# The attention mix as three single-pass products of high and low parts, with a second exponential per chunk

### What does this kernel compute?

```python
xn = layernorm(x)
q, k, v = xn @ Wq.T, xn @ Wk.T, xn @ Wv.T
score = softmax(q @ k.T, axis=-1) / sqrt(128)
x = x + score @ v                       # the mix; by linearity (score @ xn) @ Wv.T
xn2 = layernorm(x)
scores = softmax(xn2 @ w_router + b_router)
e, prob = argmax(scores), max(scores)
x = x + prob * (relu(xn2 @ w1[e] + b1[e]) @ w2[e] + b2[e])
```

### What does the change do?

The mix of a chunk becomes three single-pass float32r products: high part of `xn` times high part of the exponentials, low part of `xn` times high part, high part of `xn` times low part. ScalarE takes each chunk's exponential twice from PSUM, once rounded to float32r (`probs_hi`) and once in float32 (`probs`); VectorE or GpSimd subtracts the two to `probs_lo`. GpSimd splits each group's normalised rows into two parts (`split_rows`). `xn` and the exponentials sit in rings of three, the low parts in a ring of four. The orders of all engines are written anew: the low product of a chunk follows one or two chunks later, the scatter of rows runs one group later on GpSimd, and 9 instead of 10 expert blocks run before the tail, 3 instead of 4 of them under the last but one group. The core of the diff (ScalarE's and VectorE's orders follow the same pattern and are left out):

```diff
-    EARLY = 10
-    BESIDE = 4
+    EARLY = 9
+    BESIDE = 3
+    XN_RING, P_RING, LOW_RING = 3, 3, 4
...
-        xn = sb("xn", [P, GROUPS * T, D])
+        xn = sb("xn", [P, XN_RING * T, D])
+        xn_hl = sb("xn_hl", [P, 2, 2 * KC, D], F32R)
         keysT = sb("keysT", [P, 2, B * N], F32R)
...
-        probsT = sb("probsT", [P, KC, G])
+        probs = sb("probs", [P, P_RING, G])
+        probs_hi = sb("probs_hi", [P, P_RING, G], F32R)
+        probs_lo = sb("probs_lo", [P, LOW_RING, G], F32R)
...
+        def low_by_dve(n):
+            if n < KC:
+                return n not in (4, 6)
+            if n >= KC * LAST:
+                return n - KC * LAST not in (2, 4)
+            return n % KC in (0, 3, 5, 7)
...
+            def split_rows(k):
+                if k == 0:
+                    pool.wait_ge(ones_column, 1)
+                pool.wait_ge(xn_act, rows_by_act(k))
+                pool.wait_ge(xn_dve, 2 * min(k + 1, 2))
+                wait(pool, mixed_lo, KC * PER_BATCH * (k // PER_BATCH - 1))
+                wait(pool, mixed_hi, KC * PER_BATCH * (k // PER_BATCH - 1))
+                rows = xn[:, k % XN_RING * T:(k % XN_RING + 1) * T, :]
+                there = slice(k % 4 * T, k % 4 * T + T)
+                pool.tensor_copy(xn_hl[:, 0, there, :], rows).then_inc(xn_hi, 1)
+                pool.wait_ge(xn_hi, k + 1)
+                pool.tensor_tensor(xn_hl[:, 1, there, :], rows, xn_hl[:, 0, there, :].bitcast(F32), ALU.subtract)\
+                    .then_inc(xn_split, 1)
+            def low(n):
+                pool.wait_ge(exp_hi, n + 1)
+                pool.wait_ge(exp_ready, n + 1)
+                wait(pool, mixed_lo, n + 1 - LOW_RING)
+                pool.tensor_tensor(probs_lo[:, n % LOW_RING, :], probs[:, n % P_RING, :],
+                                   probs_hi[:, n % P_RING, :].bitcast(F32), ALU.subtract).then_inc(low_pool, 1)
...
+            split_rows(0)
+            split_rows(1)
...
             for g in range(GROUPS):
+                if g >= 2:
+                    scatter_rows(g - 2)
+                if 1 <= g < LAST:
+                    low(KC * g + 1)
+                if g >= 1:
+                    low(KC * g + 2)
+                if g >= 1:
+                    scale_x1(g - 1)
+                if g == LAST:
+                    scatter_blocks(2, 4)
                 if g >= 1 and g + 3 < GROUPS:
                     scale_rows(g + 3)
+                low(KC * g + 4)
+                if g >= 1:
+                    number_rows(g - 1)
+                if g == 0:
+                    split_rows(2)
+                if g == 1:
+                    split_rows(3)
+                if g >= 2 and g + 2 < GROUPS:
+                    split_rows(g + 2)
+                if g < LAST:
+                    low(KC * g + 6)
+                if g == LAST - 1:
+                    scatter_blocks(0, 2)
                 if g == LAST:
-                    scatter_blocks(3, 4)
-                if g >= 1:
-                    scale_x1(g - 1)
-                    number_rows(g - 1)
-                if g == LAST - 1:
-                    scatter_blocks(0, 1)
-                if g == LAST:
-                    scatter_blocks(4, 6)
-                if g >= 1:
-                    scatter_rows(g - 1)
-                if g == LAST - 1:
-                    scatter_blocks(1, 3)
-                if g == LAST:
-                    scatter_blocks(6, 9)
+                    scatter_blocks(4, 5)
+                    scatter_rows(LAST - 1)
+                    scatter_blocks(5, 8)
...
-            def exponentials(g, c):
+            def exp_high(g, c):
                 n = KC * g + c
                 act.wait_ge(st_psum, n + 1)
-                wait(act, mixed, n + 1 - KC)
-                act.activation(probsT[:, c, :], ps_st[c % 2], ACT.Exp).then_inc(exp_ready, 1)
+                wait(act, mixed_hi, n + 1 - P_RING)
+                if n >= P_RING:
+                    wait_low(act, n - P_RING)
+                act.activation(probs_hi[:, n % P_RING, :], ps_st[c % 2], ACT.Exp).then_inc(exp_hi, 1)
+            def exp_full(g, c):
+                n = KC * g + c
+                act.activation(probs[:, n % P_RING, :], ps_st[c % 2], ACT.Exp).then_inc(exp_ready, 1)
+            def exponentials(g, c):
+                exp_high(g, c)
+                exp_full(g, c)
...
-            def mix(g, c):
+            def mix_high(g, c):
                 if c == 0:
                     wait(pe, mixedT_ready, g)
+                    pe.wait_ge(xn_split, PER_BATCH * (g // PER_BATCH + 1))
                     if g == 0:
                         pe.wait_ge(wr_ready, 1)
-                pe.wait_ge(exp_ready, KC * g + c + 1)
-                pe.matmul(ps_mix[:, :], xn[:, (g // PER_BATCH) * KC + c, :], probsT[:, c, :],
-                          start=(c == 0), stop=(c == KC - 1)).then_inc(mixed, 1)
+                n = KC * g + c
+                pe.wait_ge(exp_hi, n + 1)
+                tile = (g // PER_BATCH) % 2 * KC + c
+                for half in range(2):
+                    last = pe.matmul(ps_mix[:, :], xn_hl[:, half, tile, :], probs_hi[:, n % P_RING, :],
+                                     start=(c == 0 and half == 0), stop=False)
+                last.then_inc(mixed_hi, 1)
+            def mix_low(g, c):
+                n = KC * g + c
+                wait_low(pe, n)
+                pe.matmul(ps_mix[:, :], xn_hl[:, 0, (g // PER_BATCH) % 2 * KC + c, :], probs_lo[:, n % LOW_RING, :],
+                          start=False, stop=(c == KC - 1)).then_inc(mixed_lo, 1)
...
+            for g in range(1, GROUPS):
+                last, next_to_last = g == LAST, g == LAST - 1
+                mix_high(g - 1, 7)
                 logits(g, 0)
-                if g == 0:
-                    queries(1)
+                mix_low(g - 1, 6)
                 logits(g, 1)
-                if back:
-                    attend(g - 1)
-                if g == LAST:
+                mix_low(g - 1, 7)
+                if g + 2 < GROUPS:
+                    transpose_rows(g + 2)
+                if last:
+                    down(2)
+                logits(g, 2)
+                attend(g - 1)
+                mix_high(g, 0)
+                if last:
+                    transpose_block(3)
+                mix_high(g, 1)
+                if last:
+                    up(3)
+                logits(g, 3)
+                if last:
+                    transpose_block(4)
+                mix_high(g, 2)
+                mix_low(g, 0)
+                transpose_x1(g - 1)
+                if last:
+                    mix_low(g, 1)
+                    up(4)
                     down(3)
-                if back and g + 2 < GROUPS:
-                    transpose_rows(g + 2)
-                mix(g, 0)
-                logits(g, 2)
-                if g == LAST:
-                    transpose_block(4)
-                mix(g, 1)
-                if g == 0:
-                    transpose_rows(2)
-                if back and g + 2 < GROUPS:
-                    queries(g + 2)
-                if back:
-                    transpose_x1(g - 1)
-                if g == LAST:
-                    up(4)
-                logits(g, 3)
-                if g == LAST:
-                    transpose_block(5)
-                if g == 0:
-                    queries(2)
                 if g + 1 < GROUPS:
                     near(g + 1, 0)
-                mix(g, 2)
-                if back:
-                    router(g - 1)
-                if g == LAST:
+                if g + 2 < GROUPS:
+                    queries(g + 2)
+                logits(g, 4)
+                mix_high(g, 3)
```

More of the change, by code:

```diff
@@ L192, in build_layer @@
         weight_ready = sem("weight_ready")
-        mixed = sem("mixed")
+        exp_hi = sem("exp_hi")
+        low_dve = sem("low_dve")
+        low_pool = sem("low_pool")
+        xn_hi = sem("xn_hi")
+        xn_split = sem("xn_split")
+        mixed_hi = sem("mixed_hi")
+        mixed_lo = sem("mixed_lo")
         mixedT_ready = sem("mixedT_ready")
@@ L247, in scaled2, with wait_low @@
             return r + 1 + (r == LAST)
+        def low_by_dve(n):
[4 more added lines that the diff above has]
+            return n % KC in (0, 3, 5, 7)
+        def wait_low(eng, n):
+            by_dve = sum(low_by_dve(i) for i in range(n + 1))
+            if low_by_dve(n):
+                eng.wait_ge(low_dve, by_dve)
+            else:
+                eng.wait_ge(low_pool, n + 1 - by_dve)
         def loaded(t, ring):
@@ L260, in blocks_down @@
                 return ps_t[:, 0:D]
-            return ps_mix[:, 0:D] if t >= EARLY and t % 2 == 0 else ps_max[:, G:G + D]
+            return ps_mix[:, 0:D] if t >= EARLY and (t - EARLY) % 2 == 0 else ps_max[:, G:G + D]
         def slots_from(engine, numbers_of, first, count):
@@ L307, in _ @@
             for r in range(2, GROUPS):
-                wait(sp, mixed, KC * (r - 2) - KC + 1)
```

(296 more changed lines are left out.)

74 lines of the change are left out of this document (32 added, 42 removed).

### What does the profiler show before the change?

The page is one execution under the profiler, slowest core; times in us unless marked ns, Lnnn a source line. Parts: engine busy times, 40 slices in busy tenths (PEclk is TensorE's granted clock), DMA queues, the critical chain, the costliest instruction groups (busy, mean ns, idle before and its releaser), DMA issues. The chain is left out here.

```text
span 230.6 us, 4542 instructions
## 1 busy us (share of the span) xinstructions
PE 211.1 (92%) x1190; PEld 156.0 (68%) x1190; DVE 142.8 (62%) x525; ACT 118.8 (52%) x293; POOL 94.9 (41%) x151
## 2 busy tenths in 40 slices
PE   7999899999999999999999999999999796999910
PEld 7977456666765775775766667776767795898700
DVE  3796453765667559358176866725587887287620
ACT  2515554475555565556545446455645654586600
POOL 3804002105503511720620530473268577777770
PEclk9999999999999999999999999999999979799975
DMA  4999979999999999999500026892015777677400
GB/s 126 266 244 148 279 139 267 215 212 206 207 213 201 212 216 196 204 199 202 123 2 1 30 92 215 282 318 103 13 47 168 260 247 230 201 251 225 158 11 0
DMA packets 56264, 39.95 MB, mean 173 GB/s; under 512 B 6045, under 2 KB 51744, under 8 KB 56240
## 3 DMA queue, kind: packets, MB, share of 16 engines
q1 hardware_dynamic: 53968, 35.41, 70.8%
q0 software_dynamic: 2272, 4.27, 6.3%
HBM read 7.57 MB, written 22.09 MB: 129 GB/s over the span
## 5 line engine op out<-in xcount | busy, mean ns | idle before, releaser
L994 PE MATMUL ps_st<-qT,keysT 128*128 128x512 f32 x192 | 67.7, 466 | 0.0
L1004 PE MATMUL ps_mix<-probsT,xn 128*128 128x512 f32 x128 | 64.8, 595 | 0.0
L403 POOL DMA_INDIRECT expert_rows<-pay,position x32 | 32.0, 1000 | 56.1 <-DVE nxt L589 48.5
L793 ACT ACTIVATE probsT<-ps_st 128x512 f32<-128x512 f32 x64 | 38.1, 596 | 30.8 <-PE ps_st L994 28.7
L411 POOL DMA_INDIRECT out<-block_out,block_in x39 | 38.5, 987 | 28.1 <-DVE block_out L671 20.0
L514 DVE TENSOR_REDUCE neg_max<-ps_max 128x1 bf16<-128x1024 f32 x30 | 36.8, 1225 | 16.0 <-PE ps_max L970 15.5
L994 PEld LDWEIGHTS ps_st<-qT,keysT 128*128 128x128 f32 x192 | 34.2, 189 | 17.4 <-issue 11.0
L1004 PEld LDWEIGHTS ps_mix<-probsT,xn 128*128 128x128 f32 x128 | 22.5, 189 | 6.4 <-ACT probsT L793 2.2
L827 ACT ACTIVATE hiddenT<-ps_st,block_w 128x128 f32<-128x128 f32 x58 | 18.1, 363 | 8.1 <-PE ps_st L1076 7.3
L970 PE MATMUL ps_max<-keysT,qT 128*128 128x512 f32 x60 | 20.1, 415 | 0.6 <-DVE neg_max L514 0.6
L1076 PE MATMUL ps_st<-block_T,block_w 128*128 128x128 f32 x116 | 20.0, 302 | 0.0
(11 more groups left out here) (137 smaller groups left out, 322.4 us busy)
## 6 DMA issues: line engine op xcount, KB each, us to landing
expert_rows<-pad_rows SPq DMA_DIRECT2D x64, 264.0 KB, 8.4
block_w<-w_sb SPq DMA_DIRECT2D x21, 321.0 KB, 3.0
block_w<-w_sb SPq DMA_DIRECT2D x18, 193.0 KB, 2.5
block_in<-expert_rows SPq DMA_DIRECT2D x39, 66.0 KB, 2.4
w_sb<-in_L_ffn_w SPq DMA_DIRECT2D x1, 1024.0 KB, 11.7
w_sb<-in_L_ffn_w SPq DMA_DIRECT2D x2, 512.0 KB, 10.9
out<-block_out,block_in POOLq DMA_INDIRECT x39, 2.4
x_all<-in_L_attn_x SPq DMA_DIRECT2D x2, 256.0 KB, 3.0
```

Source lines behind the costliest of these rows:

```text
L403: pool.indirect_dma_start(out=table[:, :], out_offset=bass.IndirectOffsetOnAxis(ap=position[:, r % 2, j:j + 1], axis=0), in_=pay[:, r % 2, ...
L793: act.activation(probsT[:, c, :], ps_st[c % 2], ACT.Exp).then_inc(exp_ready, 1)
L994: last = pe.matmul(ps_st[c % 2], keysT[:, kh, at:at + P], qT[:, g % 3, qh, :], start=(i == 0), stop=(i == 2))
L1004: pe.matmul(ps_mix[:, :], xn[:, (g // PER_BATCH) * KC + c, :], probsT[:, c, :], start=(c == 0), stop=(c == KC - 1)).then_inc(mixed, 1)
```

### What were the times without the change?

| what | value |
|---|---|
| time, 3 runs | 232.77, 232.77, 234.8 us |
| profiled execution, time | 232.77 us |
| its span, mean granted TensorE clock | 230.6 us, 0.965 |
| PE (TensorE) busy | 211.1 us, 92% |
| PEld (weight loads, beside PE) | 156.0 us, 68% |
| DVE (VectorE) busy | 142.8 us, 62% |
| ACT (ScalarE) busy | 118.8 us, 52% |
| POOL (GpSimd) busy | 94.9 us, 41% |
| logits, 192 matmuls | 67.7 us |
| mix, 128 matmul records | 64.8 us |

### Did it help?

The kernel now needs 12.2% more time.

The changed kernel took 260.29 and 262.27 us; against the kernel before that is a ratio of 1.122 (95% interval 1.117 to 1.127): about 29 us slower. Executions more than 1.5% above the fastest of the same kernel (here 264.68 and 267.50 us, at a mean granted clock of 0.91 instead of 0.94) are left out of every ratio and of the times given.

The account below looks back on a forecast made before the run. The prediction took TensorE to set the pace in the attention. Its saving of 5 to 7 us, plus 2 us for new waits and 1 us for the moved block, gave about -3 us: 229.8 us, range 225 to 237.

Parts of the forecast that it names:

- TensorE's saving: Attention, mix of each chunk: three single-pass products 0.77 us against 0.85 us, saving 5.1 us over 64 chunks, up to 9.6.
- the moved block: Tail: one expert block moves there from under the attention; blocks cost 1.5 us each, gaps remain, so 1 us is added.
- None fills up, but the orders are tighter, and I take 2 us for waits of TensorE that appear: Attention: ScalarE, VectorE and GpSimd keep room for the added work; new TensorE waits cost 2 us.
- half of a row maximum: Attention, 64 subtractions on VectorE and GpSimd: each half of 1225 ns by width, about 2.4 us per group on either.
- feared way to the slow side: Attention: each chunk's logits wait 0.15 us for second exponential or late subtraction; with moved block about 238 us; slower 0.26.

### Why was the prediction wrong?

The forecast was 229.8 us with a range of 225 to 237 us; the changed kernel took about 261 us. TensorE's arithmetic was right; the error lies in what the other engines' orders cost.

**TensorE's saving: right.** The forecast priced the three single-pass products at 0.77 us against 0.85 us, 5.1 us over 64 chunks. With the second exponential and the subtractions left out and GpSimd's order mended, three groups took 53.96 us instead of 56.09 us, 0.09 us less per chunk if the rest of a group's work cost the same. Even so that kernel took 232.0 us, the time before: groups 1 to 5 gave back 3.7 us (89.8 instead of 93.5 us), but the two groups with expert blocks and the tail, with one block moved and a new order, took 3.8 us more. The forecast had put 1 us on the moved block; the move was not tried alone.

**"None fills up, but the orders are tighter, and I take 2 us for waits of TensorE that appear": this step failed.** That none fills up is true. But the room in the other engines' busy time said nothing about the chain through which VectorE feeds TensorE. Three costs, measured one after another:

- *The order of two small scales on GpSimd: 12 us, the largest single step.* The diff moves the scale of the first norm's rows behind the power of the second norm, which waits for VectorE. VectorE, in order, waits for that scale 2.5 us per group (11.0 us in all), with the next row maximum behind it; TensorE waits 2.4 us in group 1 and 3.6 to 3.8 us in groups 2 to 4 for that maximum, and part of what it does behind the gap runs at the 0.50 clock (some 3 us in groups 1 to 3, over 5 us in group 4). With this scale alone put back ahead the kernel took 249.2 us; with VectorE's waiting instruction moved behind the row maximum instead, 251.8 us. Taking 2.5 us of subtractions off GpSimd in front of it, and giving them to VectorE, cured nothing (266.8 us; GpSimd idle in front of the power, VectorE's wait still 2.5 us). The diff showed this swap; the forecast wrote only that "the orders are tighter" and did not follow the scale to its consumer.
- *The subtractions on GpSimd: 9.8 us* (249.2 to 239.4 us when, with the scale back ahead, they were left out from group 1 on). The forecast priced one by half of a row maximum, 0.6 us, on either engine; it took 1.31 us on GpSimd and 0.72 us on VectorE. And it stretched VectorE: beside these subtractions the same instructions took 50.21 us of VectorE's time over three groups, without them 43.46 us. The Trainium skill, page "SBUF — State Buffer", section "Who interferes with whom", states that a VectorE instruction with two inputs in SBUF contends with a GpSimd instruction that reads SBUF, and that the ports they share are an exclusive lock. The trace agrees: the two-input shift took up to 1.33 us beside a subtraction and about 0.16 us otherwise, while row maxima out of PSUM stayed at 1.22 us. In groups 2 to 4 the drawn-out instructions bring the first row maximum 4.8 us later in all, of the 5.5 us that these groups lose.
- *VectorE's subtractions 2.0 us, the second exponential 5.4 us at most* (239.4 us to 237.4 us without VectorE's subtractions, to 232.0 us with one exponential; the last step also takes out group 0's subtractions and gives the exponentials a ring of four buffers instead of three). The forecast's feared way to the slow side, with 238 us, was that each chunk's logits wait for the second exponential or a late subtraction. That did not appear in the changed kernel: no wait of TensorE in front of logits is put down to an exponential, all of them together are 1.3 us. The subtractions did cost time, but by way of the row maxima. With subtractions out and both exponentials in, groups 2 to 4 took 55.10 us, against 53.96 us with one; more of the 5.4 us lies in the last two groups, where ScalarE also works for the expert blocks.

These steps, 12 + 9.8 + 2.0 + 5.4, make up the 29 us from the changed kernel to the time before. The main cause is thus that GpSimd holds up VectorE, and VectorE the row maxima that TensorE waits for: 12 us by the order of the scales and 9.8 us by GpSimd's subtractions, 22 of the 29 us. TensorE's wait for row maxima went with them, from 15.5 us to 6.9 us and then to under 0.8 us. How much of the 9.8 us outside groups 2 to 4 is drawn-out instructions, and how the last 5.4 us divide, stays open.

### What carries over to other kernels?

When work is added to engines that look half empty, follow each in-order queue to the instruction that the full engine waits for: here a scale moved behind another on GpSimd, about 1 us each, cost 12 us, because VectorE stood in front of the one while the other waited for VectorE, and TensorE ran part of the work behind the gap at half clock. Price an elementwise instruction on the engine that will run it, and count what it does to VectorE beside it: GpSimd's subtraction was 1.8 times as long as VectorE's, and stretched a four-column instruction of VectorE up to eightfold. A saving on the limiting engine is worth its size only where that engine never waits: the 0.09 us per chunk came out in groups 1 to 5 only when nothing else was in its way, and was lost again behind them.

### What did the runs show of the hardware?

GpSimd's two-input subtraction of 128x512 took 1.28 to 1.31 us on average, VectorE's 0.69 us without GpSimd's beside it and 0.72 us on average in the changed kernel. The Trainium skill, page "GPSIMD Engine Reference", section "Engine selection", gives about a factor of two for two-input elementwise work; the trace agrees with 1.8.

The stretching was unexpected in its size: over three groups, leaving out 12 subtractions on GpSimd freed 6.75 us of VectorE's recorded busy time (50.21 less 43.46). A VectorE instruction that is held up shows here as a long one (0.16 us as 1.33 us), not as idle time, so VectorE's busy share rose, 43.46 of 55.52 us to 50.21 of 61.02 us, without more work.

A second exponential from the same PSUM bank started 0.50 us after the first (at 107.95 and 107.45 us in the changed kernel), though each is recorded with 0.60 us: the price of one more is the distance between starts.
